# Weights of a mixture made on GpSimd, and a new order of the pieces in the head of a fused kernel

## What was changed

GpSimd makes the mix weights, in fifteen operations ahead of its first rotary products, where VectorE made them between tiles 8 to 11. The layers of the small network stand one convolution sooner in TensorE's list, and VectorE's parts of it one tile sooner (the ratios of scales four tiles sooner); the gelus and the exponential stay where they were in ScalarE's list, behind the high parts of tiles 0, 1 and 3. The first second-step key piece stands a tile sooner, the first scores a tile later, and all value pieces of step 1 stand amid the last pieces.

```diff
--- before.py
+++ after.py
@@ -245,12 +245,12 @@
 
         chunk_q = [C_Q + h for h in range(REP)]
         every = [(0, c, kt) for kt in range(KT) for c in (C_K, *chunk_q, C_V)]
-        AMID = [every[5 * i:5 * i + 5] for i in range(5)]
-        AMID.append([(1, C_K, 0)] + [(1, c, 0) for c in chunk_q])
-        AMID.append([(1, C_K, 1)] + [(1, c, 1) for c in chunk_q] + [(1, C_K, 2)])
-        AMID.append([(1, C_K, 3)] + [(1, c, 2) for c in chunk_q] + [(1, C_V, 0)])
-        BEHIND = ((1, C_Q, 3), (2, C_K, 0), (1, C_Q + 1, 3), (1, C_V, 1), (1, C_Q + 2, 3), (2, C_K, 1), (1, C_Q + 3, 3),
-                  (1, C_V, 2), (2, C_K, 2), (1, C_V, 3), (2, C_K, 3))
+        AMID = [every[0:5], every[6:10] + every[5:6], every[10:15], every[15:20], every[20:24] + [(1, C_K, 0)],
+                [(1, C_K, 1)] + [(1, c, 0) for c in chunk_q],
+                [(1, C_K, 2)] + [(1, c, 1) for c in chunk_q] + [(1, C_K, 3)],
+                [(1, c, 2) for c in chunk_q]]
+        BEHIND = ((1, C_Q, 3), (2, C_K, 0), (1, C_V, 0), (1, C_Q + 1, 3), (2, C_K, 1), (1, C_V, 1), (1, C_Q + 2, 3),
+                  (2, C_K, 2), (1, C_V, 2), (1, C_Q + 3, 3), (2, C_K, 3), (1, C_V, 3))
 
         @block.sync
         def _(sp):
@@ -483,18 +483,35 @@
                         cosine_q(n + 1, h)
                     sine_q(n + 1, h)
 
+            def mix_weights():
+
+                attR = su["attR"].rearrange("p (k t) -> p k t", k=MIX)
+                mixk = su["mixk"].rearrange("p (k o) -> p k o", k=MIX)
+                prod = su["prod"].rearrange("p (t o) -> p t o", t=TILES)
+                pool.wait_ge(su_dve, 8 + 2 * BPT)
+                pool.wait_ge(set_in, 16 * MLP_LOADS)
+                for k in range(MIX):
+                    used(pool, mix_ok, 2 * k - 1)
+                    nc.gpsimd.tensor_tensor(mixw[:, :, :] if k == 0 else prod,
+                                            attR[:, k, :].rearrange("p (t o) -> p t o", o=1).to_broadcast([P, TILES, SEQ]),
+                                            mixk[:, k:k + 1, :].to_broadcast([P, TILES, SEQ]), ALU.mult).then_inc(mix_ok, 1)
+                    if k:
+                        pool.wait_ge(mix_ok, 2 * k)
+                        nc.gpsimd.tensor_tensor(mixw[:, :, :], mixw[:, :, :], prod, ALU.add).then_inc(mix_ok, 1)
+
             take_qk(0, *range(QK))
             take_wv(0)
+            mix_weights()
             cosine_k(0)
             turn_k(0)
             add_k(0)
             for h in range(REP):
                 sine_q(0, h)
-            softmax_less_max(0)
-            softmax_norm(0)
             cosine_k(1)
             turn_k(1)
+            softmax_less_max(0)
             add_k(1)
+            softmax_norm(0)
             for h in range(REP):
                 sine_q(1, h)
             take_qk(1, C_K)
@@ -692,13 +709,13 @@
                     take_wo(n, 3)
 
             act.wait_ge(ratio_step, 4)
-            act.wait_ge(cond_done, 1)
-            nc.scalar.activation(condT, t_bank[0:TILES, 0:P], ACT.Identity).then_inc(condT_ok, 1)
             for t in range(ALONE, TILES):
-                if t == TILES - 1:
-                    exps(0)
-                    copy_v(0)
+                if t == ALONE + 1:
+                    act.wait_ge(cond_done, 1)
+                    nc.scalar.activation(condT, t_bank[0:TILES, 0:P], ACT.Identity).then_inc(condT_ok, 1)
                 for i, (n, c, kt) in enumerate(AMID[t - ALONE]):
+                    if i == 1 and t == TILES - 1:
+                        exps(0)
                     if i == 2:
                         hT_high(t)
                     if c == C_K:
@@ -710,6 +727,7 @@
                         rescale_q(n, kt, (c - C_Q,))
                     else:
                         take_q(n, c - C_Q)
+            copy_v(0)
             take_q(1, 0)
             rescale_k(2, 0)
             take_q(1, 1)
@@ -874,23 +892,7 @@
                                           t_bank[rows, :].rearrange("p (k t b) -> p k t b", k=MIX, b=BPT)[:, :, :, b])\
                         .then_inc(su_dve, 1)
 
-            def mix_weights(*kernels):
-
-                attR = su["attR"].rearrange("p (k t) -> p k t", k=MIX)
-                mixk = su["mixk"].rearrange("p (k o) -> p k o", k=MIX)
-                prod = su["prod"].rearrange("p (t o) -> p t o", t=TILES)
-                dve.wait_ge(su_dve, 8 + 2 * BPT)
-                for k in kernels:
-                    used(dve, mix_ok, 2 * k - 1)
-                    nc.vector.tensor_tensor(mixw[:, :, :] if k == 0 else prod,
-                                            attR[:, k, :].rearrange("p (t o) -> p t o", o=1).to_broadcast([P, TILES, SEQ]),
-                                            mixk[:, k:k + 1, :].to_broadcast([P, TILES, SEQ]), ALU.mult).then_inc(mix_ok, 1)
-                    if k:
-                        dve.wait_ge(mix_ok, 2 * k)
-                        nc.vector.tensor_tensor(mixw[:, :, :], mixw[:, :, :], prod, ALU.add).then_inc(mix_ok, 1)
-
-
-            between = {3: att_less_max, 4: att_rows, 5: ratios, 6: att_turned, 7: att_spread}
+            between = {1: ratios, 2: att_less_max, 3: att_rows, 5: att_turned, 6: att_spread}
             for t in range(ALONE):
                 bias_h(t)
                 if t:
@@ -996,30 +998,30 @@
 
             for t in range(ALONE, TILES):
                 bias_h(t)
-                hT_low(t - 1)
+                if t < TILES - 1:
+                    hT_low(t - 1)
                 turn_h(t)
-                if t < ALONE + 4:
-                    mix_weights(2 * (t - ALONE), 2 * (t - ALONE) + 1)
                 if t == ALONE + 4:
                     for h in range(REP):
                         cosine_q(0, h)
-                if t == ALONE + 6:
+                if t == TILES - 2:
+                    hT_low(t)
                     turn_scores(0)
                     softmax_max(0)
-            hT_low(TILES - 1)
             softmax_sum(0)
             softmax_reciprocal(0)
+            hT_low(TILES - 1)
+            rescale_v(1, 0)
             turn_probs(0)
-            rescale_v(1, 0)
+            rescale_v(1, 1)
             cosine_q(1, 0)
-            rescale_v(1, 1)
-            cosine_q(1, 1)
-            cosine_q(1, 2)
             rescale_v(1, 2)
-            cosine_q(1, 3)
-            for h in range(REP):
+            for h in range(1, REP):
+                cosine_q(1, h)
+            take_wo(0, 0)
+            context_lo(0)
+            for h in range(1, REP):
                 take_wo(0, h)
-            context_lo(0)
             dve.wait_ge(wo_scale_in, 16)
             for n in range(1, STEPS - 1):
                 body(n)
@@ -1182,7 +1184,8 @@
                                             start=g == 0, stop=g == FOLDS - 1)
                 last.then_inc(conv_done, 1)
 
-            between = {0: first_layer, 1: second_layer, 2: third_layer, 5: turn_att, 7: spread}
+            between = {0: second_layer, 1: third_layer, 4: turn_att, 6: spread}
+            first_layer()
             for t in range(ALONE):
                 convolve(t)
                 if t in between:
@@ -1329,11 +1332,11 @@
                     pe.wait_ge(su_dve, 8 + 2 * BPT)
                 convolve(t)
                 if t == ALONE:
-                    pe.wait_ge(su_dve, 8 + 2 * BPT)
-                    nc.tensor.transpose(t_bank[0:TILES, 0:P], mbias[:, :], ident).then_inc(cond_done, 1)
                     pe.wait_ge(hT_ok, TPB)
                     pe.wait_ge(h_ok, ALONE)
-                if t == ALONE + 5:
+                if t == ALONE + 1:
+                    nc.tensor.transpose(t_bank[0:TILES, 0:P], mbias[:, :], ident).then_inc(cond_done, 1)
+                if t == ALONE + 4:
                     pe.wait_ge(hT_ok, 2 * TPB)
                 for n, c, kt in AMID[t - ALONE]:
                     if (n, c, kt) == (0, C_V, 0):
@@ -1341,10 +1344,9 @@
                     if n == 1 and kt == 0 and C_Q <= c < C_V:
                         pe.wait_ge(q_out, c - C_Q + 1)
                     piece(n, c, kt)
-                if t == TILES - 3:
+                if t == TILES - 2:
                     scores(0)
-                if t == TILES - 2:
-                    turn_values(0)
+            turn_values(0)
             pe.wait_ge(hT_ok, 3 * TPB)
             for n, c, kt in BEHIND:
                 piece(n, c, kt)
```

## The computation

```python
h = conv1d(x, weight, taps=9, groups=4) + (cond @ c_weight.T)[:, :, None] + bias
q = dequant_matmul(h, qw_q, scales_q)     # 32 heads of 128, 4-bit codes, a scale per 128 rows
k = dequant_matmul(h, qw_k, scales_k)     # 8 heads
v = dequant_matmul(h, qw_v, scales_v)     # 8 heads
q, k = rope(q), rope(k)
x = x + dequant_matmul(softmax(causal(q @ k.T / sqrt(128))) @ v, qw_o, scales_o)
# a small network of three layers on cond gives 8 mixing shares for each sequence
a = gelu(cond @ W0 + b0); a = gelu(a @ W1 + b1); att = softmax(a @ W2 + b2)
mix = einsum('bk,koi->boi', att, weight_k)     # 32x32 matrix of each sequence
g = einsum('boi,bih->boh', mix, x) + (att @ bias_k)[:, :, None]
x = x + g @ kernel + bias + low_rank_updates(g)
```

## Baseline

| what | value |
|---|---|
| measured, median of 3 runs | 882.48 us |
| the profiled execution's own time, and its span | 883.58 us, 881.8 us |
| TensorE matmul busy | 859.3 us, 97% |
| VectorE / ScalarE / GpSimd busy | 78% / 74% / 67% |
| tiles 0 to 8 convolved, first projection piece begins | 35.8 us |
| first scores begin | 67.2 us |
| steady body begins (first query piece after the second scores) | 98.4 us |
| mix weights on VectorE | 15 operations of about 0.69 us, from 37.8 to 56.4 us |
| GpSimd operation on two 128x512 inputs | 1.05 to 1.6 us |

### Profiler output for the unedited kernel

One profiled execution on the slowest core, in us unless ns is written; L12 is line 12 of the kernel. 1 busy time (PEld: TensorE's weight loads), 2 busy tenths in 40 slices (PEclk: granted clock), 3 DMA queues, 4 the chain that ended last, 5 costly groups with the idle time before them and its releaser, 6 DMA issues. The chain is left out here.

```text
span 881.8 us, 17230 instructions
## 1 busy us (share of the span) xinstructions
PE 859.3 (97%) x6406; PEld 672.1 (76%) x6406; DVE 689.7 (78%) x1050; ACT 649.9 (74%) x1082; POOL 591.9 (67%) x473
## 2 busy tenths in 40 slices
PE   9988899999999999999999999999999999899997
PEld 5445678888888888888888888888888888677776
DVE  4894988888888888888888888888888888877644
ACT  2455678888888888888898889888988898762341
POOL 4042977887788778877887688868886766661342
PEclk9998999999999999999999999999999999999999
DMA  8023432212121212120212121212121111421112
GB/s 305 1 68 100 137 118 72 80 34 66 27 84 39 69 24 81 36 71 23 85 36 73 25 84 38 72 26 84 36 73 25 25 26 25 162 84 49 60 49 72
DMA packets 29187, 58.32 MB, mean 66 GB/s; under 512 B 4088, under 2 KB 10120, under 8 KB 27184
## 3 DMA queue, kind: packets, MB, share of 16 engines
q1 hardware_dynamic: 28656, 56.63, 21.6%
q10 hardware_dynamic: 448, 0.59, 0.2%
HBM read 35.70 MB, written 4.20 MB: 45 GB/s over the span
## 5 line engine op out<-in xcount | busy, mean ns | idle before, releaser
L956 DVE SCALAR_TENSOR_TENSOR acc<-bank,wo_scale,acc 128x512 f32<-128x512 f32 x512 | 371.6, 740 | 66.2 <-PE bank L1239 65.3
L602 ACT ACTIVATE bank<-bank,scale 128x512 f32<-128x512 f32 x384 | 237.3, 660 | 41.5 <-PE bank L1196 34.9
L1195 PE MATMUL bank<-hT_hi,w 128*128 128x512 f32 x640 | 260.4, 407 | 0.0
L1196 PE MATMUL bank<-hT_lo,w 128*128 128x512 f32 x640 | 251.9, 394 | 0.0
L1238 PE MATMUL bank<-ctx_hi,wo 128*128 128x512 f32 x496 | 196.8, 397 | 2.2 <-DVE acc L956 1.7
L1239 PE MATMUL bank<-ctx_lo,wo 128*128 128x512 f32 x496 | 194.5, 392 | 0.0
L434 POOL TENSOR_TENSOR work<-work,con 128x512 f32<-128x512 f32 x128 | 176.4, 1389 | 7.7 <-DVE work L909 0.6
L424 POOL TENSOR_TENSOR work<-work,con 128x512 f32<-128x512 f32 x90 | 116.5, 1294 | 51.8 <-ACT work L611 51.8
L1195 PEld LDWEIGHTS bank<-hT_hi,w 128*128 128x128 f32 x640 | 120.2, 188 | 38.5 <-issue 7.3
L1196 PEld LDWEIGHTS bank<-hT_lo,w 128*128 128x128 f32 x640 | 120.5, 188 | 23.8 <-issue 1.4
L1238 PEld LDWEIGHTS bank<-ctx_hi,wo 128*128 128x128 f32 x496 | 93.1, 188 | 28.5 <-DVE acc L956 3.8
(11 more groups left out here) (145 smaller groups left out, 1260.3 us busy)
## 6 DMA issues: line engine op xcount, KB each, us to landing
w<-in_qw SPq DMA_DIRECT2D x48, 256.0 KB, 4.0
work<-plain_k SPq DMA_DIRECT2D x64, 128.0 KB, 2.3
work<-work SPq DMA_DIRECT2D x64, 128.0 KB, 2.3
wo_land<-in_wo SPq DMA_DIRECT2D x8, 1024.0 KB, 5.2
acc<-in_xT SPq DMA_DIRECT2D x4, 1024.0 KB, 6.0
out_x<-acc SPq DMA_DIRECT2D x7, 512.0 KB, 3.2
acc<-in_x_phases SPq DMA_DIRECT2D x2, 1040.0 KB, 6.7
wo_land<-in_x_phases SPq DMA_DIRECT2D x1, 1040.0 KB, 9.1
```

The source lines that it names most:

```text
L602: nc.scalar.activation(q_bank[h][:, :], q_bank[h][:, :], ACT.Copy, scale=scale_of(n // BLOCKS, C_Q + h, kt)).then_inc(q_scaled, 1)
L956: nc.vector.scalar_tensor_tensor(out=at, in0=(s_bank, v_bank)[k % 2][:, :], scalar=wo_scale[:, bass.ds(g * PARTS + KT * h + k, 1)], in1=at ...
L1195: nc.tensor.matmul(dst[:, :], at, hi, start=kt == 0, stop=False, skip_group_check=kt > 0)
L1196: return nc.tensor.matmul(dst[:, :], at, lo, start=False, stop=True, skip_group_check=kt > 0)
```

## Forecast, written ahead of the run

TensorE, 97% busy, was taken to bound the kernel, so the start of its steady body decides. 882.5 - 11.5 + 5.5 gave about 876.5 us; predicted 876 us, range 871 to 881.

## Measured

The kernel now needs 0.83% more time.

The changed kernel takes 889.85 us (median of 4 runs, 889.56 to 890.51) against 882.62 us of the kernel before in the same runs: 7.2 us slower, a ratio of 1.0083 with a 95% interval of [1.0066, 1.0101].

What follows compares the result with a forecast made beforehand.

Steps and rivals of the forecast that it cites:

- a cost of 5.5 us ahead of the projections: Before the projections: the sooner network makes them start 5 us later, or 6 with some low clock; 5.5 in the sum.
- a gain of 11.5 us behind them: First scores and last head pieces: 12.5 us saved of 13, less about 1 us for later second-score sine products.
- The waits of the network: TensorE at second layer, third layer and attention turn: about 2.7 us more, a 2.8 us chain, and about 2.2 us.
- the low clock after them: TensorE behind the network's new waits: some low clock, making the projections start 6 us later instead of 5.
- the later first scores hide their wait: First scores, a tile later: about 5 us of projections and a convolution cover the 4.92 us sine-product wait.
- the waits of the second values would be mostly hidden: Last head pieces: spreading second values among twelve pieces mostly hides rescaling waits of 2.71 and 2.16 us.
- the last sine product of the second scores: Second scores: their sine products may now end last, taking about 1 us off the 12.5 us saved.
- the mix on GpSimd costs nothing: GpSimd before the first keys: fifteen operations take about 20 us, ending just as keys are ready; little gain alone.
- The other side of the prediction: Network waits with low clock cost 9 us, GpSimd mix makes scores wait 4 us: about 884 us; slower 0.06.

## Afterwards

### Why the prediction was wrong

The prediction said 876 us, faster by about 6; the kernel became 7.2 us slower. The direction was wrong because the two large terms, a cost of 5.5 us ahead of the projections and a gain of 11.5 us behind them, were mis-sized by 4.4 and 9 us. The gain is the larger miss: with the cost alone put right the sum would have been 876.5 + 4.4 = 880.9, still faster. With the measured sizes the sum closes, 882.6 + 9.9 - 2.5 = 890.0 against 889.85 measured, though not to the tenth, since the profiled spans behind the start of the steady body also differ by 1.2 us.

**The main cause of the slowdown is the small network one convolution sooner.** A layer that stands right behind the convolution of tile 0 or 1 waits for a gelu that ScalarE does only after the high part of that same tile; the turn of the attention behind tile 4 waits for VectorE, which waits for the exponential behind the high part of tile 3. TensorE's next convolution stands behind the layer in its list: the second one, which began at 8.31 us before, now began at 13.44. Put alone into the kernel before, this move made it 892.41 us against 882.72; taken out of the changed kernel alone, it left 880.81 us. The network's own results were wanted at no earlier time: with the network in its old place GpSimd finished the mix at 54.1 us and then still waited 1.38 us for the first keys.

**The waits of the network were forecast rightly, the low clock after them was not.** The prediction named the three new waits as 2.7 us more, 2.8 and about 2.2; the trace shows 3.91 against 1.00 before, 2.87 and 2.25 us. It left at most 1 us for low clock. The first step that failed is that term: the convolution behind the first wait took 5.43 us instead of 2.79, and the three behind the second 9.69 instead of 7.99, at a granted clock of 0.66 from 10 to 20 us and 0.83 from 20 to 30. With the same waits filled by idle matmuls, whose result nothing reads and which change nothing of what is waited for, these came back to 2.79 and 7.99 us, the granted clock to 1.00, and the time fell from 889.85 to 885.43 us. The Trainium skill, "TensorE: Matmul & The Clock Gate", in "What's actually happening", says that a monitor sets the clock by how busy the array has lately been; this case's run with filled waits agrees, with its 4.4 us.

**That the later first scores hide their wait was right.** The wait of 4.92 us is gone and the scores begin at once at 78.93 us. The convolution behind them took 2.84 us where it had taken 3.63. That was worth about 7.4 us: 4.92 of waiting and 2.5 of low clock.

**That the waits of the second values would be mostly hidden was wrong.** This is the second step that failed, and the larger one: beside the 7.4 us of the scores the prediction counted on about 4 us more from the last pieces, where by subtraction (2.5 - 7.4) about 4.9 us were lost. The prediction looked only at VectorE's rescaling between the pieces, and that wait did vanish (2.71, 0.19 and 2.16 us before, none after). But the first of these pieces needs the bank of the first values, which ScalarE must copy out first, and this had moved behind a longer line. Timeline of GpSimd and of ScalarE in the changed kernel:

```profile
84.56 1.30 POOL L445 TENSOR_TENSOR work<-work,con 128x512 f32<-128x512 f32 x1 [1.56 <-DMA work<-plain_k]
85.81 1.05 POOL L460 TENSOR_TENSOR work<-work,stat 128x512 f32<-128x512 f32 x1
```

```profile
86.90 0.63 ACT L666 ACTIVATE work<-work 128x512 f32<-128x512 f32 x1 [2.00 <-POOL work L460]
...
89.66 0.60 ACT L662 ACTIVATE v_sb<-bank 128x512 f32<-128x512 f32 x1
```

GpSimd waits for a swap of the second keys, a DMA, before it subtracts the maximum; ScalarE's exponential waits for that; the copy stands behind it and behind the rest of the rescaling, and ends at 90.26 us. TensorE waited 3.39 us for it and then ran at low clock. Two further waits of 1.33 us came from rescaled keys that stand behind a query on ScalarE, and one of 2.17 us for the last sine product of the second scores, of which the prediction allowed about 1 us. New waits of 8.2 us thus replaced old ones of 5.1. These are 3.2 of the 4.9 us; the rest, more low clock and small delays between pieces, was not told apart. The copy moved forward, with the subtraction put ahead of the sine product on GpSimd, took the kernel with the old network from 880.81 to 876.67 us. Moving the key rescaling as well removed two waits of 1.33 us and gave 876.36 us, no clear gain, since the second scores then waited 3.9 instead of 2.2 us.

**That the mix on GpSimd costs nothing fits the trace; it was not tried alone.** Its fifteen operations took from 42.96 to 62.88 us, 20 us as estimated, and GpSimd then still waited 3.06 us for the first keys. VectorE's low part of a tile, which reads two operands from SBUF, the memory that the engines share, took up to 1.76 us beside it instead of 0.68, while the bias addition out of a bank stayed at 0.69; TensorE waited for neither. The Trainium skill, "GPSIMD Engine Reference", in "Specifications", says that the two engines contend for SBUF when VectorE has two inputs from it; the trace agrees with these numbers. It also shows how: the low parts begun at 44.34, 51.80 and 61.67 us ended 0.54 to 0.55 us after the GpSimd operation that they met (at 45.17, 52.21 and 62.88 us), which fits standing still until it was over rather than running slower throughout.

**The other side of the prediction** named a 9 us network and late first keys as the way to 884 us. The first half came true (9.9 us); the second did not, and of the 9 us of missing gain about 4 lay in the copy of the values: that is what copying them sooner gave, with the network back.

### What to carry to other kernels

A small dependent layer in the list of the busiest engine costs no work but can cost its whole dependency chain: before moving it sooner, follow its producer on the other engines, here ScalarE's high part, gelu and table load, and check that the producer moves too. Price a new wait of TensorE with the low clock behind it: here 7 us of added waits cost 9.9, although 1.8 us of low clock at the old place fell away. And when a wait is taken from one producer, list every other producer of the same piece, the one that frees its bank too, in the order of its engine: waits of 1.33 us removed at one place came back, two of them, as 1.67 us at the next.

### What the runs showed of the hardware that was not expected

The same wait did not always bring the low clock. TensorE waited 3.4 us for the copy of the values in three kernels, each profiled once. In the changed kernel the granted clock from 90 to 100 us was 0.83; with the network back it was 0.52 from 80 to 90, and the low clock lasted through another wait; with the network's waits filled it was 1.00 from 80 to 90, and the pieces ran at 0.39 to 0.50 us. TensorE's timeline in that last run, right after the wait:

```profile
85.93 0.50 PE L1205 MATMUL bank<-hT_hi,wv 128*128 128x512 f32 x1 [3.38 <-ACT v_sb L662]
86.27 0.40 PE L1206 MATMUL bank<-hT_lo,wv 128*128 128x512 f32 x1
86.50 0.39 PE L1205 MATMUL bank<-hT_hi,w 128*128 128x512 f32 x1
```

So a single run shows what a wait can cost in clock, not what it will. The three kernels differ ahead of the wait, and what decides between them was not tried. Ten slow pieces begin about 0.2 us further apart than fast ones (0.43 against 0.23 us), so by this estimate differences of about two microseconds between such kernels can be this alone. That may also be part of the 4.1 us that the sooner copy gave.
